# Attention outputs kept transposed through normalisation and projection, with GpSimd scaling them and splitting blocks into two parts

## What was changed

Before, the four normalisation blocks ("norm") of a job transpose the outputs back to rows of tokens (four 128 x 128 transposes each), VectorE multiplies them by the inverse row sums, and four "turn" blocks (four transposes each) turn the rows again for the projection. In the new kernel the outputs stay transposed. "norm" is now one transpose of 16 columns of row sums; VectorE takes the reciprocal into rT; SyncE writes it to DRAM and reads it back spread over 32 partitions each (R_ot); GpSimd multiplies ot_sb by it; SyncE regroups the result into oT_raw in eight pieces; and GpSimd makes the high and low parts ("turn"). The "turn" blocks of TensorE are gone. The high and low parts of the h and q/k blocks are made by GpSimd too (split), from one raw copy that ScalarE (seven of twelve blocks) or VectorE (five) takes out of PSUM; before, ScalarE and VectorE each read PSUM once for it. The tables, the order within a group of four units and the sharing of PT copies (BOTH_ON_ACT, 27 units before, 22 now) are changed. The tail of the last job has VectorE and ScalarE in GpSimd's place.

```diff
-EARLY = [(10, ("norm", 3)), (13, ("turn", 0)), (16, ("out", 0)), (19, ("turn", 1)), (24, ("out", 1)),
-         (26, ("turn", 2)), (28, ("out", 2)), (30, ("turn", 3)), (32, ("out", 3))]
-MID = [(17, ("qk", 1, 0, 0)), (18, ("qk", 1, 0, 1)), (21, ("qk", 1, 1, 0)), (22, ("qk", 1, 1, 1)),
-       (34, ("norm", 0)), (43, ("norm", 1)), (59, ("norm", 2))]
-NEXT = [(35, ("h", 0, 0)), (37, ("h", 0, 1)), (38, ("h", 1, 0)), (39, ("h", 1, 1)),
-        (40, ("v", 0)), (44, ("v", 1)), (46, ("v", 2)), (47, ("v", 3)),
-        (49, ("qk", 0, 0, 0)), (50, ("qk", 0, 0, 1)), (51, ("qk", 0, 1, 0)), (53, ("qk", 0, 1, 1))]
-BOTH_ON_ACT = {2, 6, 11, 15, 17, 18, 19, 22, 23, 25, 26, 27, 30, 31, 33, 34, 35, 39, 42, 43, 45, 46, 47, 54, 55, 58, 62}
+EARLY = [(1, ("norm", 3)), (11, ("out", 0)), (14, ("out", 1)), (27, ("out", 2)), (30, ("out", 3))]
+MID = [(16, ("norm", 0)), (17, ("qk", 1, 0, 0)), (18, ("qk", 1, 0, 1)), (21, ("qk", 1, 1, 0)),
+       (22, ("qk", 1, 1, 1)), (32, ("norm", 1)), (48, ("norm", 2))]
+NEXT = [(34, ("h", 0, 0)), (36, ("h", 0, 1)), (37, ("h", 1, 0)), (38, ("h", 1, 1)), (42, ("v", 0)),
+        (44, ("v", 1)), (46, ("v", 2)), (47, ("v", 3)), (49, ("qk", 0, 0, 0)), (50, ("qk", 0, 0, 1)),
+        (51, ("qk", 0, 1, 0)), (53, ("qk", 0, 1, 1))]
+BOTH_ON_ACT = {2, 7, 10, 11, 14, 15, 17, 18, 21, 25, 26, 27, 30, 31, 34, 39, 41, 42, 46, 50, 58, 62}
+RAW_ON_DVE = {18, 34, 36, 37, 51}
...
+            def spread_rows(job, pr, key):
+                pair = 4 * job + pr
+                b, n = place[key]
+                sp.wait_ge(bank_freed[b], n + 1)
+                if pair:
+                    sp.wait_ge(scaled, pair)
+                sp.dma_start(row_scratch.rearrange("h (t q) -> (h t) q", q=P), rT[:]).then_inc(rows_out, 16)
+                sp.wait_ge(rows_out, 16 * (pair + 1))
+                for j in range(4):
+                    sp.dma_start(R_ot[j * HD:(j + 1) * HD, :].rearrange("p (h t) -> p h t", h=2),
+                                 row_scratch[:, 2 * j * P:2 * (j + 1) * P].partition_broadcast(HD)).then_inc(rows_in, 16)
+            def regroup(job, pr, groups=(0, 1, 2, 3)):
+                pair = 4 * job + pr
+                sp.wait_ge(scaled, pair + 1)
+                if pr == 0 and job == 0:
+                    sp.wait_ge(w_split, 4)
+                if pr == 0 and job:
+                    sp.wait_ge(turned, 4 * job)
+                if pr == 2 and job + 1 < JOBS:
+                    sp.wait_ge(part_split, split_count(job, ("h", 1, 1)))
+                for j in groups:
+                    for hh in range(2):
+                        h = 2 * pr + hh
+                        sp.dma_start(oT_raw[h % GH * HD:(h % GH + 1) * HD, h // GH, 2 * j * P:2 * (j + 1) * P],
+                                     ot_sb[j * HD:(j + 1) * HD, 2 * hh * P:2 * (hh + 1) * P]).then_inc(regroup_in[j], 16)
...
             def body(job, layer, before, after):
                 if before is not None:
                     for p in range(XE):
                         load_xe(job - 1, before, p)
+                    spread_rows(job - 1, 3, key_of(job, ("norm", 3)))
+                    regroup(job - 1, 3, (0,))
+                load_head(job, 2, UNITS * job + 8, None)
+                if before is not None:
+                    regroup(job - 1, 3, (1,))
                 if after is not None:
                     sp.wait_ge(v_moved, job + 1)
@@ -725,36 +793,44 @@
                         for s in range(2):
                             sp.wait_ge(x_left[s], 32)
                     sp.dma_start(xa[:], x_of(after, job + 1 - B * after).rearrange("(t p) d -> p t d", p=P)).then_inc(xa_in, 16)
-                load_head(job, 2, UNITS * job + 8, None)
+                if before is not None:
+                    regroup(job - 1, 3, (2, 3))
                 load_head(job, 3, UNITS * job + 16, None)
+                spread_rows(job, 0, key_of(job, ("norm", 0)))
                 if before is not None:
                     store(job - 1, before, 0, key_of(job, ("out", 0)))
                     after_store(job - 1, 0)
                     load_xe(job - 1, before, 3)
-                load_head(job, 4, UNITS * job + 24, [key_of(job, ("qk", 1, w, 1)) for w in range(2)])
+                load_head(job, 4, UNITS * job + 24, (job, 1))
                 if before is not None:
                     store(job - 1, before, 1, key_of(job, ("out", 1)))
                 load_head(job, 5, UNITS * job + 32, None)
+                regroup(job, 0)
+                spread_rows(job, 1, key_of(job, ("norm", 1)))
+                load_head(job, 6, UNITS * job + 40, None)
+                regroup(job, 1)
                 if before is not None:
                     store(job - 1, before, 2, key_of(job, ("out", 2)))
-                load_head(job, 6, UNITS * job + 40, None)
+                load_head(job, 7, UNITS * job + 48, None)
                 if before is not None:
                     store(job - 1, before, 3, key_of(job, ("out", 3)))
-                load_head(job, 7, UNITS * job + 48, None)
+                spread_rows(job, 2, key_of(job, ("norm", 2)))
...
-                    probs = PT[:, j:NT:HT, kt, :] if h % 2 == 0 else PT[:, kt, j:NT:HT, :]
+                    probs = PT[:, 2 * j:2 * j + 2, kt, :] if h % 2 == 0 else PT[:, kt, 2 * j:2 * j + 2, :]
...
                 if kind == "norm":
-                    for i in range(4):
-                        final = nc.tensor.transpose(ps[:, i * P:(i + 1) * P], ot_sb[:, i * P:(i + 1) * P], ident[:])
-                elif kind == "turn":
-                    for i in range(4):
-                        t, c = 2 * what[1] + i // DC, i % DC
-                        final = nc.tensor.transpose(ps[:, i * P:(i + 1) * P], o_sb[:, t, c * P:(c + 1) * P], ident[:])
+                    cols = slice(2 * NT * what[1], 2 * NT * (what[1] + 1))
+                    final = nc.tensor.transpose(ps[0:2 * NT, 0:P], rsum[:, cols], ident[:])
                 elif kind == "out":
                     hi, lo = oT(what[1], last)
                     for i in range(2):
                         for c in range(DC):
-                            at = slice((DC * i + c) * P, (DC * i + c + 1) * P)
+                            at = slice((2 * c + i) * P, (2 * c + i + 1) * P)
...
-                    needs = None
-                    if what[0] == "norm":
-                        pe.wait_ge(ot_done, 4 * job + what[1] + 1 if what[1] < 3 else 4 * job)
-                    elif what == ("turn", 0):
-                        needs = key_of(job, ("norm", 3))
-                    elif what[0] == "out":
-                        needs = key_of(job, ("turn", what[1]))
+                    if what[0] == "out":
+                        pe.wait_ge(turned, 4 * (job - 1) + what[1] + 1)
                     elif what == ("v", 0):
-                        needs = key_of(job, ("h", 1, 1))
-                    one_block(("B", job, u), what, lay, job + 1, needs)
+                        pe.wait_ge(part_split, split_count(job, ("h", 1, 1)))
+                    one_block(("B", job, u), what, lay, job + 1)
...
+            def raw_part(key, what, layer, job):
                 kind, ps = what[0], bank(key)
                 b, n = place[key]
                 if kind == "h":
                     c, nh = what[1:]
+                    if job == 1:
+                        act.wait_ge(w_split, 4)
+                    elif c == 0 and nh == 0:
+                        act.wait_ge(turned, 4 * (job - 1))
+                    if c == 1:
+                        act.wait_ge(part_split, split_count(job - 1, ("h", 0, nh)))
                     act.wait_ge(bank_filled[b], n + 1)
-                    copy(hT_hi[:, c, nh * HALF:(nh + 1) * HALF], ps[:], ACT.Relu).then_inc(h_hi_done, 1)
-                elif kind == "qk":
+                    copy(raw_h(nh), ps[:], ACT.Relu).then_inc(bank_freed[b], 1)
+                else:
                     g, w, nh = what[1:]
-                    if not (g == 0 and job == 0):
-                        for s in range(2):
-                            act.wait_ge(head_in[s], 128 * (4 * job + 2 * g))
+                    for s in range(2):
+                        act.wait_ge(head_in[s], 128 * (4 * job + 2 * g))
                     act.wait_ge(bank_filled[b], n + 1)
-                    copy(st_hi[w][:, nh * HALF:(nh + 1) * HALF], ps[:], ACT.Identity,
-                         bias=b_qk[:, layer, w, g:g + 1]).then_inc(qk_hi_done, 1)
-                elif kind == "turn":
+                    copy(st_lo[w][:, nh * HALF:(nh + 1) * HALF].bitcast(F32), ps[:], ACT.Identity,
+                         bias=b_qk[:, layer, w, g:g + 1]).then_inc(bank_freed[b], 1)
...
-                    pr = what[1]
-                    cols = slice(16 * pr, 16 * pr + 16)
                     dve.wait_ge(bank_filled[b], n + 1)
-                    nc.vector.reciprocal(rinv[:, cols], rsum[:, cols]).then_inc(rinv_done, 1)
-                    dve.wait_ge(rinv_done, 4 * job + pr + 1)
```

(164 more changed lines are left out.)

175 lines of the change are left out of this document (108 added, 67 removed).

## The program it belongs to

```python
# layer 2
attn = softmax(where(adj == 0, -inf, q @ k.T * scale))
o = (attn @ v).transpose(0, 2, 1, 3).reshape(b, n, d)
o = o @ w_proj + b_proj
return o + layernorm(o) * ln_gamma + ln_beta
# layer 3
scores = q @ k.T / sqrt(32) + (1 - adj) * -1e9
return (softmax(scores) @ v).reshape(b, n, d) @ Wo + bo
# around each layer
x = x + layer(relu(layernorm(x)), adj)
```

## Where the time went without the edit

| what | us |
|---|---|
| median of 3 runs | 2843.71 (2842.48 to 2844.73) |
| the profiled execution | 2842.75 |
| its span, from first to last instruction | 2841.0 |
| PE busy (TensorE matmuls) | 2813.3 (99%) |
| DVE busy (VectorE) | 2314.6 (81%) |
| ACT busy (ScalarE) | 2174.7 (77%) |
| POOL busy (GpSimd) | 588.5 (21%) |

### One profiled run, no edit

One profiled execution on the slowest core, in us unless ns is written; L12 is line 12 of the kernel. 1 busy time (PEld: TensorE's weight loads), 2 busy tenths in 40 slices (PEclk: granted clock), 3 DMA queues, 4 the chain that ended last, 5 costly groups with the idle time before them and its releaser, 6 DMA issues.

```text
span 2841.0 us, 59790 instructions
## 1 busy us (share of the span) xinstructions
PE 2813.3 (99%) x23968; PEld 2261.6 (80%) x23968; DVE 2314.6 (81%) x4295; ACT 2174.7 (77%) x3928; POOL 588.5 (21%) x536
## 2 busy tenths in 40 slices
PE   8999999999999999999999999999999999999998
PEld 7888888678778777878787878787877787778776
DVE  6776766888888888888888898888888888888876
ACT  3000002989898989898989888998989898989897
POOL 2231321104132232314141424010101010101000
PEclk9999999999999999999999999999999999999999
DMA  3001003333232323332324253333232333333232
GB/s 130 30 30 60 30 30 80 79 72 86 69 96 60 92 66 94 72 94 64 98 62 98 65 145 79 88 77 86 69 89 72 86 79 86 75 76 80 70 75 64
DMA packets 123586, 217.16 MB, mean 76 GB/s; under 512 B 20016, under 2 KB 88240, under 8 KB 123312
## 3 DMA queue, kind: packets, MB, share of 16 engines
q1 hardware_dynamic: 122160, 209.14, 29.4%
q0 software_dynamic: 1152, 4.19, 0.5%
HBM read 53.87 MB, written 25.17 MB: 28 GB/s over the span
## 4 chain that ended last, share of the span: by engine, by line
PE 79%; DVE 3%; ACT 1%; issue 0%; DMA 0%; SPq 0%; DVEq 0%; ACTq 0%
PE t_ring_ps L807 32%; PE t_ot_ps L835 16%; PE t_s_ps L794 16%; PE t_ring_ps L777 4%; PE t_ring_ps L779 4%; PE t_ring_ps L778 4%; DVE t_T L1068 1%; PE t_ring_ps L852 1%; PE t_ring_ps L856 1%; DVE PT L1145 1%; ACT PT L987 1%; PE t_ring_ps L871 1%; ACT t_T L981 0%; DVE t_hT_lo L1080 0%; DVE mask L1151 0%
## 5 line engine op out<-in xcount | busy, mean ns | idle before, releaser
L1068 DVE CUSTOM_DVE_ANT_0 t_T<-t_s_ps,mask 128x1024 f32<-128x1024 f32 x1024 | 1240.2, 1216 | 54.0 <-PE t_s_ps L794 52.4
L981 ACT ACTIVATE t_T<-t_T,t_low 128x1024 f32<-128x1024 f32 x1024 | 1176.4, 1153 | 61.1 <-DVE t_low L1068 61.1
L807 PEld LDWEIGHTS t_ring_ps<-ident,t_T 128*128 128x128 f32 x8192 | 934.3, 141 | 228.8 <-issue 81.5
L807 PE MATMUL t_ring_ps<-ident,t_T 128*128 128x128 f32 x8192 | 1102.5, 275 | 11.3 <-DVE t_hT_lo L1080 4.8
L987 ACT ACTIVATE PT<-t_ring_ps 128x512 f32<-128x512 f32 x1456 | 813.2, 598 | 109.2 <-PE t_ring_ps L807 88.9
L794 PE MATMUL t_s_ps<-t_k,t_q 128*128 128x512 f32 x2048 | 720.6, 433 | 1.5 <-DVE t_low L1068 0.9
L1145 DVE COPY PT<-t_ring_ps 128x512 f32<-128x512 f32 x592 | 409.1, 691 | 140.6 <-PE t_ring_ps L807 136.9
L835 PE MATMUL t_ot_ps<-PT,shared 128*32 128x256 f32 x8192 | 494.9, 382 | 0.3 <-ACT PT L987 0.3
L835 PEld LDWEIGHTS t_ot_ps<-PT,shared 128*32 128x32 f32 x8192 | 240.0, 109 | 224.8 <-issue 68.9
L273 ACT ACTIVATE g_yT_hi<-g_ps 128x512 fp32r<-128x512 f32 x64 | 38.3, 599 | 379.3 <-PE g_ps L205 379.3
L794 PEld LDWEIGHTS t_s_ps<-t_k,t_q 128*128 128x128 f32 x2048 | 315.0, 191 | 10.6 <-DVE t_low L1068 3.2
(11 more groups left out here) (183 smaller groups left out, 3521.1 us busy)
## 6 DMA issues: line engine op xcount, KB each, us to landing
t_q<-t_st_hi SPq DMA_DIRECT2D x256, 128.0 KB, 2.3
t_q<-t_st_lo SPq DMA_DIRECT2D x256, 128.0 KB, 2.4
t_k<-t_st_hi SPq DMA_DIRECT2D x256, 128.0 KB, 2.4
t_k<-t_st_lo SPq DMA_DIRECT2D x256, 128.0 KB, 2.4
shared<-x_after_graph_layers SPq DMA_DIRECT2D x8, 1024.0 KB, 6.4
t_xe<-x_after_graph_layers SPq DMA_DIRECT2D x32, 256.0 KB, 3.1
x_after_layer<-t_xe SPq DMA_DIRECT2D x32, 256.0 KB, 2.2
shared<-x_after_layer SPq DMA_DIRECT2D x8, 1024.0 KB, 6.4
```

The costliest lines, as they stand in the source:

```text
L807: last = nc.tensor.transpose(banks[b][:, i * P:(i + 1) * P], T[u % RING][:, kt * P:(kt + 1) * P], ident[:])
L981: nc.scalar.activation(T[u % RING][:], T[u % RING][:], ACT.Exp, bias=low[:, u % RING:u % RING + 1], scale=-1.0, accum_out=rsum[:, u:u + 1] ...
L1068: nc.vector.tensor_tensor_reduce(out=T[u % RING][:], in0=s_ps[u % 2][:], in1=mask[:, qt, :], scale=1.0, scalar=3.4e38, op0=ALU.add, op1=AL ...
```

## Forecast, written ahead of the run

The prediction took TensorE to bound the attention phase. From 2843.7 us it took 49 us for removed transposes and added 3 us for lateness of GpSimd and transfers: 2798 us, between 2786 and 2826 us.

## Timing with the edit

Run time went down by 1.6%.

The new kernel takes 2797.8 us (median of 4 runs, 2797.58 to 2799.18), the kernel before 2843.7 us. The ratio is 0.984 (95% interval 0.9823 to 0.9857): 45.9 us less.

What follows compares the result with a forecast made beforehand.

Steps and rivals of the forecast that it cites:

- The bound: Attention phase: TensorE bounds it, busy 407.04 of 408 us; removed work comes off unless another engine or transfer holds it.
- The size of the steady gain: Attention phase: 56 us of TensorE transposes removed, 7 us put back, about 49 us less.
- lateness of GpSimd and the transfers: Attention phase: GpSimd's work fits but in a fixed order; its lateness and the transfers' cost 3 us in all.
- The tail: Last value product to first projection: multiplication, regrouping transfer and two part operations take about as long as the earlier 4.5 us.
- The sum: Whole kernel: 2843.7 - 49 + 3 = 2798 us.
- GpSimd: Attention jobs: 34 us of new work beside 42 us, 76 of some 133 us a job; it fits.
- The strongest way to slower: SyncE's queue: late head loads or parts stall TensorE 0.8 us at 128 heads, 102 us, giving 2897 us; chance of slower 0.08.

## Afterwards

### Why the prediction was right, and where its terms were off

The main cause of the result is that transposes left TensorE, which bounds the attention phase. Between the first and the last value product 240 turn transposes and 188 norm transposes are gone. By their starts in the trace each took 0.109 us, so 46.7 us; that stretch became 48.8 us shorter (2323.8 to 2275.0 us), and the whole kernel 45.9 us (2843.7 to 2797.8 us). With 448 transposes of the identity, which nothing reads, put back in their places in the new kernel and nothing else changed, it took 2841.05 us: 43.3 us of the gain were gone, though GpSimd, ScalarE and VectorE had the work of the new kernel.

Point by point:

- The bound. The prediction said that TensorE's removed work comes off as long as nothing else starts to hold it, and that ScalarE and VectorE would not, as they lose work too. That held, and the condition weighed more than its one clause told. With 384 transposes taken out of the kernel before and no work taken off the others, 21 us came off instead of some 40 us: 19 us turned into waits of at most 0.4 us each, most of them for VectorE's mask operation and for ScalarE's copies. Cutting the operations of both engines on those blocks as well brought 9 us back. So such transposes are worth nearly their full price in the new kernel (43 us for 448) and half of it in the old one (21 us for 384), while the rest of the change is worth 2 us as long as they stay. That the new order of work has a share in it is argued and not tried alone: some 13 us of the waits stayed after the relief, and that for the mask operation still measured 8.7 us (1.4 us in the kernel before, 3.6 us in the new one), although VectorE then had no more work than in the new kernel (343.42 and 343.83 of 408 us). ScalarE's load was hardly cut by the relief (by 1.5 of 368.25 us), so a part of the 13 us can be its own. Giving VectorE work back in the new kernel cost 32 us, but that was 192 us of it, and the change had taken off 64 us; it shows that VectorE is close to holding TensorE, and not what the 64 us are worth.
- The size of the steady gain, 49 us less for the whole kernel and 3 us more for lateness of GpSimd and the transfers. The 49 us held: 46.7 us by the transposes in the steady part, which is 48.8 us shorter. The lateness was there, and larger than 3 us: TensorE's weight loads wait 9.9 us in all, 23 times, for GpSimd's low part of the outputs. But 15 older waits for VectorE's low part of h, 8.3 us, are gone in the new kernel, which the prediction had not counted; on balance nothing was lost.
- The tail. The prediction said that it would take about as long, and this step failed: it grew by 4.4 us. It had left out the trip of the last row sums to DRAM and back, which holds the multiplication until 3.15 us after the last value product. Without that trip the kernel took 2795.25 us, 2.6 us less, and the first projection came 4.6 instead of 7.7 us after the last value product; the steps that the prediction did count took 4.6 us, and it had given them 4.5 us. It had also not seen that TensorE stands idle for those 7.7 us and comes back at 1.2 GHz: its granted clock was 0.52 for the next 5 us, and the projections were 0.21 instead of 0.12 us apart. With 60 transposes of the identity in the gap the clock stayed at 1.00 and the kernel took 2795.67 us, 2.1 us less. The Trainium skill, "TensorE: Matmul & The Clock Gate", Part 1, says that the array runs at 1.2 GHz when idle and at 2.4 GHz when busy; the 0.52 and 1.00 agree.
- The sum. The lateness that did not cost on balance (3 us) and the tail that did (4.4 us) nearly cancel. That 2798 us was met so closely is luck: its terms were not that exact. (The profile of the new kernel starts its value products 0.9 us earlier than the one before, 500.8 against 501.7 us; four runs of its variants start them at 501.7 or 501.8 us, so this is scatter.)
- GpSimd. It was forecast to have 76 us of work a job and to be in time. It has 223.98 us in 408 us of the first attention layer, which is 79 us in a job of 143.5 us, as the value products of the new kernel space its jobs. The prediction took a job of 136 us before and 133 us after; by the value products it was 146.6 us before, and with that its own terms give 45 + 34 = 79 us. The casts into the high parts took 0.62 us (616 ns) where half a wider copy had given 0.52 us; the subtractions took 1.29 us as forecast. It was not always in time, as said above.
- The strongest way to slower, head loads that come late behind the row sums and stores on SyncE's queue, did not come about: TensorE's weight loads wait for a transfer into k once, 0.3 us, as in the kernel before.

### What to carry to other kernels

Price work taken off the bounding engine by its spacing in the trace, and then ask of each engine that hands it data whether it can keep the shorter beat: the cut of 384 transposes was worth half its price when the feeding engines kept their load and their order. Busy time does not show this: TensorE was busy 99% of the span in the old and the new kernel, and 406.54 of 408 us in the run that lost half. Look at the tail by itself: a trip through DRAM that is hidden in the steady state holds the work behind the last product, and an idle TensorE restarted at the lower clock.

### What the runs showed of the hardware

- The reciprocal of 16 partitions x 128 columns, read from PSUM, takes 0.94 us; that of 128 partitions x 16 columns, with as many elements, took 0.25 us in the kernel before, read from SBUF. So the total of the elements does not set the time; that the 128 elements of a partition do is likely, but the two also differ in where they read. It put some 44 us (64 x 0.69) back on VectorE. The lines of the kernel before and of the new one:

```profile
L1107 DVE RECIPROCAL t_rinv<-t_rsum 128x16 f32<-128x16 f32 x61 | 15.1, 248 | 5.8 <-PE t_ring_ps L852 4.7
```
```profile
L1222 DVE RECIPROCAL t_rT<-t_ring_ps 16x128 f32<-16x128 f32 x60 | 56.4, 939 | 0.0
```

- GpSimd's busy time nearly doubled (588.5 to 1126.7 us) without slowing VectorE's mask operation, which reads one operand from PSUM and one from SBUF: it took 1216 ns before and 1215 ns after. The Trainium skill, "GPSIMD Engine Reference", Key points, names contention with VectorE for operations with two SBUF inputs or in a two-port mode; the mask operation has one SBUF input, and its unchanged time agrees.
- TensorE's granted clock had fallen to 0.52 behind 7.7 us without work in the tail; with 60 transposes of the identity in that gap it was 1.00 at the same place. With the gap shortened to 4.6 us, and nothing in it, the projections were still 0.21 us apart. In the kernel before, with transposes in a gap of 4.5 us, they were 0.12 us apart.
